# Reciprocal row sums of an attention kernel: from ones-times-diagonal products to one transpose and two steps of DMA

## The edit

`rinv` stops after the reciprocals (128 partitions x 16). TensorE transposes them to 16 rows of 128, ScalarE copies those to SBUF, SP stores them to a buffer in device memory (8 KB) and, when the store has landed, issues four reads, one for each chunk, that put 512 reciprocals on all 128 partitions of `racc`. The diagonals, the ones products and the four copies are gone. The row sums are read after the low part of tile 6 instead of 8, the transpose stands after pair 7 of chunk 2, and the products of `u_sums` for chunks 0, 1 and 2 stand after the low parts 0, 3 and 7 of chunk 3 (before: 0 and 1 ahead of them, 2 after the seventh).

```diff
-            def spread_rinv(c, it):
-                pe.wait_ge(rdiag_done, it * NC + c + 1)
-                if c >= 2:
-                    pe.wait_ge(rinv_done, it * NC + c - 1)
-                nc.tensor.matmul(quad0[:, 3 - c % 2, :], ones[:], r_diag[:, c].rearrange("p a b -> p (a b)"),
-                                 start=True, stop=True).then_inc(rspread_pe, 1)
+            def turn_rinv(it):
+                pe.wait_ge(rinv_known, it + 1)
+                nc.tensor.transpose(quad0[0:NT, 3, 0:P], rinv_col[:], g.ident[:]).then_inc(rturn_pe, 1)
...
-                    if t == 9:
-                        spread_rinv(0, it)
-                        spread_rinv(1, it)
-                    if t == 11:
-                        spread_rinv(2, it)
-                        spread_rinv(3, it)
-                pe.wait_ge(rinv_done, it * NC + NC)
+                    if t == 7:
+                        turn_rinv(it)
+                pe.wait_ge(rinv_turned, it + 1)
...
-            def rinv_copy(c, it):
-                act.wait_ge(rspread_pe, it * NC + c + 1)
-                nc.scalar.activation(racc[:, c % 2, c // 2, :], quad0[:, 3 - c % 2, :], ACT.Copy
-                                     ).then_inc(rinv_done, 1)
+            def rinv_copy(it):
+                act.wait_ge(rturn_pe, it + 1)
+                if it:
+                    act.wait_ge(rinv_stored, it * 16)
+                nc.scalar.activation(rinv_rows[:], quad0[0:NT, 3, 0:P], ACT.Copy).then_inc(rinv_turned, 1)
...
                 for t in range(AHEAD, MT):
                     high_part(t, 2, it)
-                    if t == 11:
-                        rinv_copy(0, it)
-                        rinv_copy(1, it)
-                rinv_copy(2, it)
-                rinv_copy(3, it)
+                    if t == 8:
+                        rinv_copy(it)
...
-                nc.vector.reciprocal(rinv_col[:], rsum[:])
-                dve.drain()
-                for c in range(NC):
-                    diagonal(nc, g, r_diag[:, c], rinv_col[:, c * TPC:(c + 1) * TPC], TPC).then_inc(rdiag_done, 1)
+                nc.vector.reciprocal(rinv_col[:], rsum[:]).then_inc(rinv_known, 1)
...
-                dve.wait_ge(rinv_done, it * NC + c + 1)
+                dve.wait_ge(rinv_here[c], 16 * (it + 1))
...
-                    if t == 8:
+                    if t == 6:
                         rinv(it)
-                u_sums(0, it)
-                u_sums(1, it)
                 for t in range(MT):
                     low_part(t, 3, it)
-                    if t == 7:
-                        u_sums(2, it)
+                    if t in (0, 3, 7):
+                        u_sums((0, 3, 7).index(t), it)
...
+        @block.sync
+        def _(sp):
+            for it in range(ITERS):
+                sp.wait_ge(rinv_turned, it + 1)
+                for c in range(NC):
+                    if it:
+                        sp.wait_ge(rinv_here[c], 16 * it)
+                sp.dma_start(rinv_dram.rearrange("(t p) -> t p", p=P), rinv_rows[:]).then_inc(rinv_stored, 16)
+                sp.wait_ge(rinv_stored, 16 * (it + 1))
+                for c in range(NC):
+                    sp.dma_start(racc[:, c % 2, c // 2, :], rinv_dram[chunk(c)].partition_broadcast(P)
+                                 ).then_inc(rinv_here[c], 16)
```

More of the change, by code:

```diff
@@ L489, in attention @@
     u_lo = [place(f"u_lo{c}", [P, DH, CW], F32R, u_at[c] + DH * CW * 4) for c in range(NC)]
-    r_diag = place("r_diag", [P, NC, TPC, P], F32, spot(0, 2))
+    rinv_rows = g.tiny("rinv_rows", [NT, P])
+    rinv_dram = nc.dram_tensor("rinv", (S,), F32).ap()
+    rinv_here = g.semaphores(*(f"rinv_here{c}" for c in range(NC)))
     t_r = place("t_r", [P, 2, CW], F32, spot(1, 6))
@@ L501, in attention @@
     rinv_col = g.c_rstd
-    (score_pe, drained, nmax, exped, rz_done, scaled, hi_done, lo_done, pair_pe, racc_done, rs_pe, rdiag_done,
-     rspread_pe, rinv_done, u_done, u_hi_done, u_lo_done, hn_pe, r_pe, z_pe, xn_pe, tr_done, tz_done, n_in_done,
+    (score_pe, drained, nmax, exped, rz_done, scaled, hi_done, lo_done, pair_pe, racc_done, rs_pe, rinv_known,
+     rturn_pe, rinv_turned, rinv_stored, u_done, u_hi_done, u_lo_done, hn_pe, r_pe, z_pe, xn_pe, tr_done, tz_done, n_in_done,
      n_done, half_done, hn_read, h_done, h_hi_done, h_lo_done, sq_done, ss_pe, ss_read, ndiag_done, nspread_pe,
@@ L507, in attention @@
         "score_pe", "drained", "nmax", "exped", "rz_done", "scaled_e", "hi_done", "lo_done", "pair_pe", "racc_done",
-        "rs_pe", "rdiag_done", "rspread_pe", "rinv_done", "u_done", "u_hi_done", "u_lo_done", "hn_pe", "r_pe",
+        "rs_pe", "rinv_known", "rturn_pe", "rinv_turned", "rinv_stored", "u_done", "u_hi_done", "u_lo_done", "hn_pe", "r_pe",
         "z_pe", "xn_pe", "tr_done", "tz_done", "n_in_done", "n_done", "half_done", "hn_read", "h_done", "h_hi_done",
```

## What the kernel has to compute

```python
for _ in range(NUM_ITERS):                       # 3
    q_proj = rmsnorm(slots, slot_norm_w) @ Wq.T
    scores = einsum('bkd,bmd->bkm', q_proj, k_proj) * SCALE      # 2048 x 1601
    attn = softmax(scores, axis=-2)                              # over the 2048 slots
    attn = attn / (sum(attn, axis=-1, keepdims=True) + EPS)      # row sums: one per slot
    updates = einsum('bkm,bmd->bkd', attn, v_proj)
    slots = gru_cell(updates, slots, ...)
```

## Baseline

| | |
|---|---|
| median of 3 runs | 1383.92 us (1382.39 to 1385.2) |
| profiled execution | 1385.14 us, span 1383.3 us, mean granted TensorE clock 0.966 |
| busy over the span | PE 1295.2 us (94%), DVE 972.1 us (70%), ACT 758.5 us (55%), POOL 209.0 us (15%) |
| 186 to 220 us, first iteration's spread | PE 33.10, DVE 22.16, ACT 14.43 us busy of 34.00; DMA share 0.00 |
| 419 to 453 us, second iteration's | PE 33.10, DVE 22.17, ACT 14.94 us busy of 34.00; DMA share 0.00 |

### Profiler output for the unedited kernel

One profiled execution on the slowest core, in us unless ns is written; L12 is line 12 of the kernel. 1 busy time (PEld: TensorE's weight loads), 2 busy tenths in 40 slices (PEclk: granted clock), 3 DMA queues, 4 the chain that ended last, 5 costly groups with the idle time before them and its releaser, 6 DMA issues. The chain is left out here.

```text
span 1383.3 us, 22612 instructions
## 1 busy us (share of the span) xinstructions
PE 1295.2 (94%) x7828; PEld 1140.9 (82%) x7828; DVE 972.1 (70%) x1816; ACT 758.5 (55%) x1267; POOL 209.0 (15%) x196
## 2 busy tenths in 40 slices
PE   3799999999999999999999488999999999999993
PEld 3578777887877887787788478999999999999993
DVE  6647765667776566777545757887777777777776
ACT  4446644336664333766422254767666677676660
POOL 3200003510000430000152402700000000000036
PEclk9889999999999999999999589999999999999997
DMA  9100000000000000000000445967776776677656
GB/s 310 34 1 1 1 1 0 1 1 1 0 1 0 1 1 1 0 1 1 0 0 1 152 149 163 309 211 218 205 207 209 207 208 207 207 207 206 205 174 205
DMA packets 79222, 138.64 MB, mean 100 GB/s; under 512 B 7662, under 2 KB 45871, under 8 KB 79151
## 3 DMA queue, kind: packets, MB, share of 16 engines
q1 hardware_dynamic: 74942, 129.33, 31.0%
q0 software_dynamic: 3072, 8.39, 1.8%
q10 hardware_dynamic: 1136, 0.02, 0.0%
HBM read 115.95 MB, written 21.76 MB: 100 GB/s over the span
## 5 line engine op out<-in xcount | busy, mean ns | idle before, releaser
L93 PE MATMUL quad<-x_hi,w_hi 128*128 128x256 f32 x960 | 275.8, 287 | 7.3 <-DVE hid L1486 3.7
L95 PE MATMUL quad<-x_lo,w_hi 128*128 128x256 f32 x960 | 272.4, 284 | 0.0
L94 PE MATMUL quad<-x_hi,w_lo 128*128 128x256 f32 x960 | 272.3, 284 | 0.0
L991 DVE TENSOR_TENSOR w_lo<-w_raw,w_hi 128x768 fp32r<-128x768 f32 x232 | 221.3, 954 | 12.5 <-ACT w_hi L987 12.1
L987 ACT ACTIVATE w_hi<-w_raw 128x768 fp32r<-128x768 f32 x240 | 201.5, 840 | 19.9 <-DMA w_raw<-in_w 19.6
L93 PEld LDWEIGHTS quad<-x_hi,w_hi 128*128 128x128 f32 x960 | 184.8, 193 | 9.5 <-DVE hid L1486 5.3
L94 PEld LDWEIGHTS quad<-x_hi,w_lo 128*128 128x128 f32 x960 | 184.9, 193 | 0.0
L95 PEld LDWEIGHTS quad<-x_lo,w_hi 128*128 128x128 f32 x960 | 184.7, 192 | 0.0
L1427 ACT ACTIVATE act_g<-quad 128x256 f32<-128x256 f32 x240 | 92.1, 384 | 158.5 <-PE quad L95 158.3
L1486 DVE TENSOR_TENSOR hid<-act_g,quad 128x256 f32<-128x256 f32 x240 | 100.8, 420 | 107.5 <-PE quad L95 105.7
L822 DVE TENSOR_TENSOR ring_lo<-E,ring_hi 128x512 fp32r<-128x512 f32 (+1 forms) x156 | 106.6, 722 | 45.1 <-ACT ring_hi L704 45.1
(11 more groups left out here) (238 smaller groups left out, 2608.9 us busy)
## 6 DMA issues: line engine op xcount, KB each, us to landing
w_raw<-in_w SPq DMA_DIRECT2D x240, 384.0 KB, 3.8
expert_out<-y_rows SPq DMA_DIRECT2D x29, 256.0 KB, 2.3
ex_rows<-expert_in SPq DMA_DIRECT2D x28, 256.0 KB, 4.5
expert_in<-zeros SPq DMA_DIRECT2D x2, 2816.0 KB, 21.3
x_rows<-in_x SPq DMA_DIRECT2D x4, 512.0 KB, 5.7
x<-in_x SPq DMA_DIRECT2D x4, 512.0 KB, 5.6
expert_in<-xn SPq DMA_DIRECT2D x8, 256.0 KB, 2.5
out<-x SPq DMA_DIRECT2D x16, 128.0 KB, 2.6
```

The costliest lines, as they stand in the source:

```text
L93: nc.tensor.matmul(dst, w_hi, m_hi, start=start, stop=False)
L94: nc.tensor.matmul(dst, w_lo, m_hi, start=False, stop=False)
L95: return nc.tensor.matmul(dst, w_hi, m_lo, start=False, stop=stop)
L991: ops.tensor_tensor(g.w_lo[w][:, cols], raw, g.w_hi[w][:, cols].bitcast(F32), ALU.subtract).then_inc(g.w_split[k], 1)
```

## Measured

Change in run time: -1.0%.

The changed kernel took 1369.53 us (median of 4 runs, 1367.86 to 1373.77), the kernel before 1384.35 us beside it. The ratio is 0.990 with a 95% interval from 0.9875 to 0.9924: 14.8 us less, where the interval reaches from 10.5 to 17.3 us. The forecast was 1373.3 us.

A forecast was written before the change was run, and what follows sets the result against it. The prediction took TensorE as the bound, busy 33.10 of 34.00 us around the spread. Its terms, 10.4 + 2.4 - 1.2 - 1.0 = 10.6 us saved, gave 1373.3 us, range 1370.0 to 1379.0 us.

The forecast's parts named there:

- The products' time: Four fp32 spread products per iteration leave TensorE: 1.73 us per pair, 3.46 us per iteration, 10.4 us saved in three.
- The bubble at the start of chunk 3: TensorE's 0.8 us gap before chunk 3, its low part late behind copies and sums, disappears: 2.4 us saved in three iterations.
- The transposes: Three transposes added on TensorE, 0.4 us each with their gaps: 1.2 us lost in all.
- The waits: Pair 9 held by ScalarE's wait for the transpose, and transfers just about hidden: 1 us allowed in all.
- chain of near 7 us: Store about 2.3 us and read about 4.5 us, just about hidden behind TensorE's five pairs of products, 6.9 us.
- the rival of a 12 us chain: Transfers of about 12 us block VectorE before chunk 3's low part 1; TensorE stalls 5 us per iteration, about 1387 us; slower: 0.04.
- all of the gain lies on TensorE's path around the change: The whole forecast gain of 10.6 us was placed on TensorE's path.

The follow-up runs named there:

- the second pair of traces: Both kernels run once more, unaltered: the changed kernel took 1368.37 us, ratio 0.9883 to before; the kernel before took 1384.27 us.

## Looking back

### Why the prediction was right in its direction and short by 4 us

**The main cause.** The kernel became faster because TensorE, which was busy 33.10 of 34.00 us there, no longer makes four fp32 products of ones with diagonals in each iteration. When those products alone were put back into the changed kernel, each iteration's stretch from the row sums to chunk 3 grew from 11.9 to 15.3 us, and the kernel from 1368.37 to 1381.19 us on the same chip, against 1384.05 us before the change. The direction held. The measured 1369.53 us lies half a microsecond below the range of 1370 to 1379 us, and the forecast gain of 10.6 us was 4 us short of the measured 14.8 us; the step that failed is the last one below.

**The products' time, forecast 10.4 us: right.** It was read from the distance of starts, 1.73 us for two products. Put back alone, they cost 3.42 us an iteration (15.34 against 11.92 us), 10.3 us in all. Had their 24 recorded durations of 592 ns been added up instead, 14.2 us would have come out, since neighbouring products overlap.

**The bubble at the start of chunk 3, forecast 2.4 us: right in size, its cause half borne out.** The forecast blamed the copies on ScalarE and the sums on VectorE. With the copies put back and the sums left in their new places the gap of 0.8 us was there again, with the same wait for a low part; with the products alone there was none. The copies are enough to make it; the sums without the copies were not tried.

**The transposes, forecast 1.2 us: too dear.** One cost 0.12 us on TensorE's line, 0.4 us in all. The 0.4 us each had been taken from the length of transposes of the trace, 421 ns; what counts is by how much it moves the next product.

**The waits, forecast 1.0 us: 1.4 us, and of one kind only.** Pair 9 of chunk 2 came 0.48 us late in each iteration, because ScalarE had to copy the transposed rows before it could make that pair's high part. The transfers cost TensorE nothing: the store landed in 1.3 us, the reads in 3.7 us, the first sum began 4.5 us after the store was issued, and VectorE waited for a transfer twice, 0.5 us together. The forecast's chain of near 7 us was too long, and the rival of a 12 us chain that would stall TensorE by 5 us an iteration never came near. By the Trainium skill, page DMA: Bandwidth & Descriptors, section "Anatomy of one DMA — SWDGE (gpsimd) path", a transfer from GpSimd has a fixed cost of about 2.0 us. The 8 KB store here was issued from SP, not from GpSimd, and took 1.3 us, so it does not test that figure.

With these four terms at their measured size the sum is 10.3 + 2.4 - 0.4 - 1.4 = 10.9 us, and the three stretches show just that (3.64, 3.61 and, in the second pair of traces, where the clock was alike, 3.62 us). That this comes so near to the forecast 10.6 us is in part luck: the transposes were put 0.8 us too dear and the waits 0.4 us too cheap.

**What the forecast left out: the expert layers.** It said that all of the gain lies on TensorE's path around the change and took the rest of the program as unmoved. But the expert layers, with the same code, took 540.2 and 540.3 us in two traces of the changed kernel and 543.9 and 543.2 us in two of before. Some 1.7 and 1.0 us of that (first and second trace) go with a transfer of an instruction queue (q8): before the change one fell among the first weight loads of these layers, ScalarE waited 3.3 to 4.1 us for the first weights instead of 2.3, and TensorE was that much later after its first 48 products there. Putting 24 one-column products onto TensorE in the three iterations, whose own time is 0.9 us an iteration, brought the transfer, a wait of 4.0 us and 542.2 us back, 1.9 us more than in the changed kernel. So a few more instructions ahead are enough for it: the transfer stood 3.6 us after the start of the layers then, and 8.8 us after it in the changed kernel. The Trainium skill, page Runtime: NRT & Kernel Launch, section "Instruction fetch mechanics", says that an engine's instructions are fetched in blocks of 16 KiB by a DMA queue of its own; the trace agrees for q8, with 39 transfers and 0.64 MB, 16 KB each, while those of the other instruction queue, q14, are of 8 KB. Shown is that transfer and wait come and go together, in seven traces of seven; that the one delays the other is argued, and how is open, as q8 had only 1.1% of the DMA engines in that stretch.

The other 1.9 us, in both traces, are the lower clock: after a wait of 1.7 us that all traces have, TensorE ran products of 256 columns at 0.42 instead of 0.28 us in both traces of before, and in neither of after. The kernels with the products put back, full or one column wide, did not fall there either; the one with products and copies did. So in these seven traces the fall goes with the four copies an iteration on ScalarE, but one trace of that kernel is little, the copies lie more than 100 us earlier, and why it should be so stays open. The medians are 14.8 us and, in the second comparison, 15.7 us apart; the stretches (10.9 us) and the expert layers (3.7 and 3.0 us) make 14.6 and 13.9 us of that. The rest stays open; in the traces the opening of the program, whose code is the same in both, alone made 0.9 and 1.7 us.

### What to carry to other kernels

Price an instruction on a busy TensorE by the distance between the starts around it, both when it is taken away and when it is added. A round trip through device memory of 8 KB out and 256 KB back to each of four places took under 5 us to its first use and cost TensorE nothing here: it had five pairs of other products to make between the transpose and the products that come behind that use. A change of some microseconds can come with a like change in code far behind it; compare the untouched stages of the two traces before the whole difference is put down to the change, and run both kernels a second time.

### What was not expected of the hardware

- The number of instructions ahead of a stage went with that stage's time: with 24 more one-column products on TensorE in the attention, the expert layers took 542.2 instead of 540.2 us.
- Soon after 32 one-column passes, TensorE ran 5 to 12 products of 512 columns at a distance of 0.43 instead of 0.23 us (1.2 instead of 2.4 GHz), in every iteration of all seven traces; both kernels pay it, 1.4 us at 7 products.
- The transpose of 128x16 by a 128-column identity is recorded with 0.27 us and costs 0.12 us.
